# Expert rows weighted in SBUF and added into a DRAM copy of x by accumulating scatters

### Which function is being tuned?

```python
gate_probs = softmax(x @ gate_w + gate_b)
top_v, top_i = top_k(gate_probs, 2)          # two experts for every token
top_w = softmax(top_v)                       # layer 1: top_v / top_v.sum()
for e in range(8):
    ce = sum(where(top_i == e, top_w, 0))    # the token's weight for expert e
    h  = relu(x @ w1[e] + b1[e])             # 256 -> 1024
    ye = h @ w2[e] + b2[e]                   # 1024 -> 256
    out = out + ce[..., None] * ye
```

### What does the change do?

`phase_combine` is gone. The routing stage transposes the pair weights and writes them to `weight_dram`, and copies x to `acc` in DRAM. In every step of the expert stage GpSimd now also gathers the block's 256 weights (two indirect DMAs of 128 numbers of 4 bytes), ScalarE multiplies `res` by them before it goes on to the next block's relus, and the two scatters add into `acc`, where they overwrote rows of `results` before. A scatter waits for the previous block's scatters. Empty slots go to spare rows behind the 2048 tokens. At the end of the stage x is read back from `acc` with statistics taken (first mixture), or `acc` is copied to the output (second). `x_dram` is gone too; the graph layer reads x back from `acc`.

```diff
 # phase_route, sync
+                sp.dma_start(k.weight_dram.rearrange("(r p) o -> r (p o)", p=P), weight_rows[:]).then_inc(w.weight_out, 16)
...
+                sp.dma_start(k.acc[0:N].rearrange("(n p) d -> p n d", p=P), k.x[:]).then_inc(w.acc_in, 16)
+                sp.dma_start(k.acc[N:N + BLK].rearrange("(n p) d -> p n d", p=P), k.x[:, 0:BT, :]).then_inc(w.acc_in, 16)
+                sp.wait_ge(w.weight_out, 16)
 # phase_experts, sync, after the last block
+                sp.wait_ge(res_out[0], 16 * BT * (NB // 2 + 1))
+                sp.wait_ge(res_out[1], 16 * BT * (NB // 2))
+                if out is None:
+                    total = k.acc[0:N].rearrange("(n p) d -> p n d", p=P)
+                    for q in range(QS):
+                        sp.dma_start(k.x[:, FOUR * q:FOUR * q + FOUR, :], total[:, FOUR * q:FOUR * q + FOUR, :]).then_inc(fetched[q], 16)
+                else:
+                    sp.dma_start(out.rearrange("(p n) d -> p (n d)", p=P), k.acc[0:N].rearrange("(p n) d -> p (n d)", p=P)).then_inc(stored, 16)
+                    sp.wait_ge(stored, 16)
 # phase_experts, scalar, the end of a step
                         high_w2(b + 1, 1 - u, past + u, 0, True)
+                    act.wait_ge(weight_in[u], 16 * BT * (past + 1))
+                    for s in range(BT):
+                        act.wait_ge(y_sb, b * BT + s + 1)
+                        nc.scalar.activation(res[:, u, s, :], res[:, u, s, :], ACT.Copy, scale=weight_now[:, u, s:s + 1]).then_inc(res_ready, 1)
 # phase_experts, gpsimd
+                def weigh(b, u):
+                    for s in range(BT):
+                        pool.indirect_dma_start(out=weight_now[:, u, s:s + 1], out_offset=None, in_=k.weight_dram,
+                                                in_offset=bass.IndirectOffsetOnAxis(ap=weight_row[:, u, s:s + 1], axis=0)).then_inc(weight_in[u], 16)
...
+                    if two:
+                        pool.wait_ge(weight_in[u], 16 * BT * past)
+                    nc.gpsimd.tensor_copy(weight_row[:, u, :], k.weight_of[:, ds(b * BT, BT)]).then_inc(weights_picked, 1)
+                    pool.wait_ge(weights_picked, b + 1)
                     if two:
                         pool.wait_ge(res_out[u], 16 * BT * past)
                     nc.gpsimd.tensor_copy(row_now[:, u, :], k.row_of[:, ds(b * BT, BT)]).then_inc(rows_picked, 1)
                     if left >= 2:
                         gather(b + 2, u)
+                    weigh(b, u)
                     pool.wait_ge(rows_picked, b + 1)
-                    pool.wait_ge(y_sb, (b + 1) * BT)
+                    if first:
+                        pool.wait_ge(w.acc_in, 32)
+                    else:
+                        pool.wait_ge(res_out[1 - u], 16 * BT * (past + u))
+                    pool.wait_ge(res_ready, (b + 1) * BT)
...
-                        pool.indirect_dma_start(out=k.results, out_offset=bass.IndirectOffsetOnAxis(ap=row_now[:, u, s:s + 1], axis=0),
-                                                in_=res[:, u, s, :], in_offset=None).then_inc(res_out[u], 16)
+                        pool.indirect_dma_start(out=k.acc, out_offset=bass.IndirectOffsetOnAxis(ap=row_now[:, u, s:s + 1], axis=0),
+                                                in_=res[:, u, s, :], in_offset=None, compute_op=ALU.add).then_inc(res_out[u], 16)
```

More of the change, by code:

```diff
@@ L211, in _ @@
                 g.iota(tile_i[:], pattern=[[1, TOP * NT]], base=0, channel_multiplier=0).then_inc(consts, 1)
-                g.iota(spare_i[:], pattern=[[P, ST]], base=TOP * N + 1, channel_multiplier=1).then_inc(consts, 1)
+                g.iota(spare_i[:], pattern=[[0, NB], [P, BT]], base=N, channel_multiplier=1).then_inc(consts, 1)
                 pool.wait_ge(consts, 8)
@@ L566, in block_norm @@
         tile_ready, pair_ps, pair_sb = k.sem("tile_" + name), k.sem("pair_ps_" + name), k.sem("pair_sb_" + name)
-        w_in, x_away = k.sem("w_in_" + name), k.sem("x_away")
+        w_in = k.sem("w_in_" + name)
         WIN = 5
@@ L577, in _ @@
             sp.dma_start(g.mlp_rows[:, 1], I["L1_gnn_dec_mlp_W"].rearrange("(c p) n -> p c n", p=P)).then_inc(w_in, 16)
-            sp.dma_start(k.x_dram, k.x[:]).then_inc(x_away, 16)
             sp.wait_ge(w_in, 16 * WIN)
-            sp.wait_ge(x_away, 16)
         @block.vector
@@ L607, in expert_weights @@
     w.w2_in = [k.sem(f"w2_in{u}_{name}") for u in range(2)]
+    w.acc_in, w.weight_out = k.sem("acc_in_" + name), k.sem("weight_out_" + name)
     return w
@@ L659, in phase_route @@
         expert_f = sb("expert_f", [P, NB])
+        weight_rows = sb("weight_rows", [TOP * NT, P])
+        ps_w = ctx.enter_context(nc.psum_tensor("ps_w" + name, [TOP * NT, P], F32))
         ps_l = ctx.enter_context(nc.psum_tensor("ps_l" + name, [P, 512], F32))
@@ L664, in phase_route @@
         dve_done, lanes_ready, holder_ps = k.sem("dve_done_" + name), k.sem("lanes_" + name), k.sem("holder_ps_" + name)
+        weight_ready, weight_ps, weight_sb = (k.sem(s + name) for s in ("weight_", "weight_ps_", "weight_sb_"))
         xn_out, at_tile_ready, tile_hot_ready, expert_ready = (k.sem(s + name) for s in ("xn_out_", "at_tile_", "tile_hot_", "expert_"))
@@ L688, in _ @@
                 nc.tensor.matmul(ps_c[:, 1, 0:NT * E], k.ones[:], flat(both[:]), start=True, stop=True).then_inc(count_ps, 1)
+                pe.wait_ge(weight_ready, 1)
+                nc.tensor.transpose(ps_w[:], k.pair_w[:].rearrange("p c n -> p (c n)"), k.ident[:]).then_inc(weight_ps, 1)
                 for c in range(TOP):
@@ L705, in _ @@
                     act.wait_ge(diff_ready, 1)
-                    nc.scalar.activation(k.pair_w[:, :, 1], k.pair_w[:, :, 1], ACT.Exp).then_inc(diff_exp, 1)
+                    nc.scalar.activation(k.pair_w[:, 1, :], k.pair_w[:, 1, :], ACT.Exp).then_inc(diff_exp, 1)
+                act.wait_ge(weight_ps, 1)
+                nc.scalar.activation(weight_rows[:], ps_w[:], ACT.Copy).then_inc(weight_sb, 1)
             @block.vector
@@ L737, in _ @@
                 if layer == 0:
-                    v.tensor_tensor(k.pair_w[:, :, 1], top[:, :, 1], top[:, :, 0], ALU.subtract).then_inc(diff_ready, 1)
+                    v.tensor_tensor(k.pair_w[:, 1, :], top[:, :, 1], top[:, :, 0], ALU.subtract).then_inc(diff_ready, 1)
                     dve.wait_ge(diff_exp, 1)
-                    link(v.tensor_scalar(stat[:], k.pair_w[:, :, 1], 1.0, None, ALU.add))
-                    link(v.reciprocal(k.pair_w[:, :, 0], stat[:]))
-                    link(v.tensor_tensor(k.pair_w[:, :, 1], k.pair_w[:, :, 1], k.pair_w[:, :, 0], ALU.mult))
+                    link(v.tensor_scalar(stat[:], k.pair_w[:, 1, :], 1.0, None, ALU.add))
+                    link(v.reciprocal(k.pair_w[:, 0, :], stat[:]))
+                    v.tensor_tensor(k.pair_w[:, 1, :], k.pair_w[:, 1, :], k.pair_w[:, 0, :], ALU.mult).then_inc(weight_ready, 1)
                 else:
@@ L746, in _ @@
                     link(v.reciprocal(stat[:], stat[:]))
-                    for c in range(TOP):
-                        chain.did(v.tensor_tensor(k.pair_w[:, :, c], top[:, :, c], stat[:], ALU.mult))
+                    link(v.tensor_tensor(k.pair_w[:, 0, :], top[:, :, 0], stat[:], ALU.mult))
+                    v.tensor_tensor(k.pair_w[:, 1, :], top[:, :, 1], stat[:], ALU.mult).then_inc(weight_ready, 1)
                 dve.wait_ge(count_ps, 1)
@@ L802, in _ @@
                 link(v.scalar_tensor_tensor(out=holder[:], in0=ps_i[:, ST:2 * ST], scalar=float(P), in1=token_f[:], op0=ALU.mult, op1=ALU.add))
+                link(v.tensor_scalar(token_f[:], holder[:], -1.0, 0.0, ALU.add, ALU.max))
+                chain.did(v.tensor_copy(k.weight_of[:], token_f[:]))
+                link(v.tensor_scalar(wrap[:], token_f[:], float(N), -float(N), ALU.is_ge, ALU.mult))
+                link(v.tensor_tensor(token_f[:], token_f[:], wrap[:], ALU.add))
+                chain.did(v.tensor_copy(k.token_of[:], token_f[:]))
                 link(v.tensor_scalar(wrap[:], holder[:], 0.0, None, ALU.is_equal))
                 link(v.tensor_tensor(wrap[:], wrap[:], k.spare[:], ALU.mult))
[L806 to L811, removed]
+                link(v.tensor_tensor(k.row_of[:], wrap[:], token_f[:], ALU.add))
             @block.gpsimd
@@ L825, in _ @@
                 sp.wait_ge(xn_out, 64)
+                sp.wait_ge(weight_sb, 1)
+                sp.dma_start(k.weight_dram.rearrange("(r p) o -> r (p o)", p=P), weight_rows[:]).then_inc(w.weight_out, 16)
                 sp.wait_ge(logit_ps, 1)
@@ L838, in split_products, with phase_experts @@
     return nc.tensor.matmul(out, w_lo, x_hi, start=False, stop=stop)
-def phase_experts(k, layer, w):
+def phase_experts(k, layer, w, out=None):
     nc = k.nc
@@ L862, in phase_experts @@
         res = sb("res", [P, 2, BT, D])
+        weight_row, weight_now = sb("weight_row", [P, 2, BT], I32), sb("weight_now", [P, 2, BT])
```

(36 more changed lines are left out.)

### What does the profiler show before the change?

How to read it: one execution, slowest core, us unless ns; L and a number is a source line. 1 busy time by engine, 2 the same in 40 slices (tenths; PEclk the granted TensorE clock), 3 DMA queues, 4 the chain that set the end, 5 groups by cost and what they waited for, 6 DMA issues and landing times. The chain is left out here.

```text
span 1593.2 us, 23312 instructions
## 1 busy us (share of the span) xinstructions
PE 1265.0 (79%) x7645; PEld 978.3 (61%) x7645; DVE 1122.7 (70%) x1791; ACT 956.5 (60%) x1132; POOL 414.9 (26%) x492
## 2 busy tenths in 40 slices
PE   2899999519999997169998995387874569999990
PEld 2879898518999997143343342222222569999990
DVE  3626566476898986526768898466779568889883
ACT  2436364215676764349999992599962146767661
POOL 0000010123454542300111202243412034545433
PEclk9999999658999999589999997799986579999995
DMA  7500000134777782503222130144530257777754
GB/s 293 210 0 1 1 0 0 53 132 161 240 245 240 241 244 92 176 1 128 83 106 105 79 132 0 53 161 156 189 127 1 99 179 239 242 243 246 239 154 165
DMA packets 112289, 217.33 MB, mean 136 GB/s; under 512 B 14936, under 2 KB 86000, under 8 KB 103792
## 3 DMA queue, kind: packets, MB, share of 16 engines
q1 hardware_dynamic: 101248, 191.57, 35.4%
q0 software_dynamic: 8832, 24.13, 4.7%
q10 hardware_dynamic: 2160, 1.02, 0.2%
HBM read 171.01 MB, written 45.68 MB: 136 GB/s over the span
## 5 line engine op out<-in xcount | busy, mean ns | idle before, releaser
L1441 DVE TENSOR_TENSOR edge<-edge,adjT 128x2048 f32<-128x2048 f32 x80 | 186.2, 2331 | 121.0 <-ACT edge L1310 120.7
L970 ACT ACTIVATE hid_x<-ps_hx,b_sb 128x256 f32<-128x256 f32 x368 | 154.2, 472 | 179.0 <-PE ps_hx L838 178.8
L1304 ACT ACTIVATE edge<-f,f_half 128x2048 f32 x104 | 206.6, 1990 | 6.9 <-PE ps_att_enc L1371 6.7
L836 PE MATMUL ps_hx<-rows_hi_x,w_hi_x 128*128 128x256 f32 x736 | 206.3, 280 | 2.8 <-DVE rows_lo_x L995 2.8
L836 PE MATMUL ps_yx<-w_hi_x,hid_hi_x 128*128 128x256 f32 x736 | 207.6, 282 | 0.0
L838 PE MATMUL ps_hx<-rows_hi_x,w_lo_x 128*128 128x256 f32 x736 | 205.9, 280 | 0.0
L837 PE MATMUL ps_hx<-rows_lo_x,w_hi_x 128*128 128x256 f32 x736 | 205.8, 280 | 0.0
L837 PE MATMUL ps_yx<-w_lo_x,hid_hi_x 128*128 128x256 f32 x736 | 203.8, 277 | 0.0
L838 PE MATMUL ps_yx<-w_hi_x,hid_lo_x 128*128 128x256 f32 x736 | 203.7, 277 | 0.0
L1310 ACT ACTIVATE edge<-edge 128x2048 f32<-128x2048 f32 x104 | 196.5, 1893 | 0.0
L1341 POOL COPY near<-xn 128x64 f32<-128x64 f32 (+1 forms) x128 | 85.4, 673 | 346.6 <-PE ps_att_enc L1371 208.5
(11 more groups left out here) (276 smaller groups left out, 2575.9 us busy)
## 6 DMA issues: line engine op xcount, KB each, us to landing
kept_dram<-x SPq DMA_DIRECT2D x24, 1024.0 KB, 3.9
x<-kept_dram SPq DMA_DIRECT2D x24, 1024.0 KB, 4.9
xn<-in_L_ffn_w SPq DMA_DIRECT2D x23, 1024.0 KB, 5.8
xnT<-in_L_ffn_w SPq DMA_DIRECT2D x23, 1024.0 KB, 7.2
xn<-in_L_ffn_W SPq DMA_DIRECT2D x23, 1024.0 KB, 5.9
xnT<-in_L_ffn_W SPq DMA_DIRECT2D x23, 1024.0 KB, 7.5
adj_rows<-in_adj SPq DMA_DIRECT2D x16, 1024.0 KB, 11.2
got_c<-results SPq DMA_DIRECT2D x16, 512.0 KB, 8.3
```

Of the source, the lines that this page charges most:

```text
L836: nc.tensor.matmul(out, w_hi, x_hi, start=start, stop=False)
L970: nc.scalar.activation(hid[:, m, :], ps_h[:, m, :], ACT.Relu, bias=b1_sb[:, u, m:m + 1]).then_inc(hid_full, 1)
L1304: nc.scalar.activation(g.edge[:, c % g.RING, :], g.f1[:, ds(hp * 2 + q, 1), :].rearrange("p o t -> p (o t)"), ACT.Tanh, scale=0.5, bias=g. ...
L1441: v.tensor_tensor(masked, slot, k.adjT[:, j, :], ALU.mult).then_inc(edge_ready, 1)
```

### What were the times without the change?

| What | Value |
|---|---|
| Median time | 1592.94 us |
| Profiled execution, its time and its span | the span is 1593.2 us; its time lies among the three runs, 1591.75 to 1594.32 us |
| PE busy, DVE busy, ACT busy, POOL busy | 1265.0, 1122.7, 956.5, 414.9 us |
| 560 to 583 us (expert stage): PE, DVE, ACT, POOL busy of 23.00 us | 23.00, 20.64, 15.12, 10.73 us |
| Granted TensorE clock and DMA share there | 1.00 and 0.80 |
| Scatter `results<-res_x`, issue to landing, median | 5.4 us |

### Did it help?

Run time went up by 9.0%.

The kernel takes 1736.24 us (median of four runs, 1735.15 to 1737.29) against 1592.51 us (four runs of the kernel before, one more than in the table above): a ratio of 1.0897, 95% interval 1.0882 to 1.0913. It is 143.7 us slower. The profiled execution has a span of 1735.5 us where it had 1593.2 us.

The account below looks back on a forecast made before the run. A circle through each block's weight gathers was to bound the expert stages at 14.7 us a block instead of 11.3: 44 x 3.4 = 150 us lost against 27 us saved, predicting 1715 us, range 1635 to 1795 us.

Parts of the forecast that it names:

- The circle: Expert stages: scatters, row gathers, weight gathers, ScalarE's scaling and next scatters form a loop; 13.3 to 16 us a block, 14.7 taken.
- the issue: GpSimd, each block: first scatter to last row gather's issue 5.0 us, to the last weight gather at about 8 us.
- a lengthening by accumulation: Expert stages: accumulating writes can lengthen the circle, since the weights queue behind them; no size given.
- the landing: Expert stages: the last weight gather lands 3.4 to 6.0 us after about 8 us.
- the loss: Both expert stages: 44 intervals, each 3.4 us longer, cost 150 us.
- the saving: Two combine stages (23.2 and 24.7 us) replaced by a read and a copy, 10 to 12 us each: about 27 us.
- TensorE's clock: Expert stages: TensorE's clock can fall with the gaps; no size given.
- The way to the other side: Weight gathers land in about 2 us, scatters cost no more: block 11.6 us, about 1579 us; chance of faster 0.08.

### Why was the prediction right, and where its sizes were off?

The kernel is 143.7 us slower because every block of the two expert stages waits for its own weights: GpSimd gathers them only after the scatters of the block before and after two row gathers, ScalarE cannot scale or go on to the next relus until they land, and the next scatters wait for ScalarE. ScalarE stands idle for 314 us until weights land, in 44 of the 46 blocks, and the mean block grew from 11.35 to 15.43 us. That this place in the order is the cause, and not the work, was shown by gathering the same weights one block earlier with all else kept: the block fell to 11.72 us, ScalarE's idle time before its scalings by 160 us, and the kernel by 159 us to 1576.9 us, 1% faster than the 1593.9 us that the kernel before took beside it.

**The circle was the forecast's main term, and it is what happened.** It was put at 13.3 to 16 us a block (its terms add up to 13.2 to 15.8), 14.7 taken; it measured 15.43. In one ordinary block (scatters at 565.63 and 580.76 us, 15.13 us apart) it adds up as 10.56 us from the first scatter to the last weight gather's issue, 2.81 us until ScalarE starts on it, and 1.76 us of scaling and hand-over; the means over both mixtures are 10.3, 3.3 and 1.8 us. The forecast had 8 us, 3.4 to 6.0 us and 1.8 us.

So the mis-sized part was the issue. Up to the last row gather's issue it took 6.65 us, where the forecast took 5.0 over from the kernel before: GpSimd spends 1.73 us on an accumulating scatter where a plain one took 1.03 us. From there to the last weight gather's issue it took 3.91 us where about 3 were added: the first weight gather kept GpSimd for 1.92 us, and 1.3 was taken for a gather with its gap. With plain scatters in the same place the block fell by 1.8 us, to 13.67. The forecast named a lengthening by accumulation, since the weights queue behind the writes, but gave it no size and did not say where they queue. It is in GpSimd's issue order and not in the landing: ScalarE started 3.3 us after the last weight gather's issue, in the mean, and 3.7 us with plain scatters.

The sum came as near as it did partly by luck. The issue was too short and the landing, at 4.9 us in the middle, too long, and the loss and the saving were both too small: the loss was put at 150 us and was 180, the saving at 27 us and was 39.

**The saving missed the way into the removed stage.** The read of x with its statistics took 11.8 us and the copy to the output 8.9 us, in place of 23.2 and 24.7 us, which makes 27.3 us: as forecast. Missing was the way into the combine stage. Its loads started 11.7 and 11.6 us after the last block's first scatter; the new reads, which SyncE issues within the expert stage, start 5.7 us after it in both. That is another 12 us, and it is the change of stage, not the landing of the scatters: in the kernel before the last scatters landed 2.4 us after their issue (at 631.05 and 1558.12 us), and the loads started some 8.0 us after that; in the kernel after they landed 3.7 to 3.9 us after their issue (at 720.87 and 1722.88 us), and the reads started within 0.2 us.

**TensorE's clock was named as a risk and did little here.** Between 400 and 600 us its mean granted clock is 0.94 where it was 1.00, but over all blocks the first half of the result stands ready 3.7 us in the mean before ScalarE starts on it, so a TensorE that is late by less than that should cost nothing. With the weight gathers issued ahead of the row gathers, which took 1641.7 us, that slack was 0.9 us in the mean: there TensorE waited 4.57 us for rows in one block, and its clock fell to 0.50.

**The way to the other side that was named** was a block of 11.6 us and a time of 1579 us, if the small gathers landed in about 2 us and scatters cost no more than now. The landing came close, 2.8 us behind the last issue in the block above, and yet that block took over 15 us, because the 10.6 us of issue before it stand in the circle too. That step's condition was put on the wrong part: not a fast landing but an earlier issue gives this time, and with the weights gathered a block ahead the kernel does take 1576.9 us, in blocks of 11.72 us.

**An expectation after the prediction that half failed:** taking the row gathers out of the circle, by issuing the weights ahead of them in the same step, should have given 12.3 us a block and gave 13.23. The rows, asked for later, came too late for TensorE's transposes in some blocks, and in 32 of the 46 the weights still came last, with a median landing of 4.2 us where it had been 3.3.

The Trainium skill (DMA: Bandwidth & Descriptors, "Anatomy of one DMA — SWDGE (gpsimd) path") fits a DMA that GpSimd issues by about 2.0 us and its bytes over 436 GB/s. By that, as an estimate, a weight gather of 512 bytes lands in 2.0 us; the trace has 2.3 to 7.3 us from its issue, median 3.3, the issue of about 1 to 2 us within, so only its shortest come near the fit. What the fit doesn't hold is the work on GpSimd in front of it, 10.6 us here.

The same page ("Rules for kernel authors") asks that an accumulate to bytes which another accumulate may touch waits for that one's semaphore. The kernel's wait for the scatters of the block before follows this rule. With it kept and the weights a block ahead, GpSimd was idle for only 0.17 us before the two scatters looked at (561.34 and 573.16 us), so it cost nothing to speak of there; no run leaves it out.

### What carries over to other kernels?

When a pipeline step gets a new input, ask in which place of the issuing engine's order its request stands: a request that stands behind the consumer's own last output closes a circle, and every issue and landing on it is paid once a block, though no engine is full. Ask for the input one block ahead, before anything is saved on the transfer itself, and see that the issuing engine has room for it: here its own issues then fill the block. Reordering within the step gave back 95 us here where a block ahead gave 159, since what was now last came late in its turn. When a stage is removed, count also the way into it, from its predecessor's last write to its first load.

### What did the runs show of the hardware that was not expected?

- An accumulating indirect scatter of 128 rows of 1 KB takes GpSimd 1.73 us to issue on average; the same instruction without the accumulation takes 1.14 us in the same place (1.03 in the kernel before); these are means over all 92 of each kernel. From issue to landing it took 4.1 us in the median, against 2.9 us with plain scatters in the same place; but plain ones took 5.4 us in the kernel before, and accumulating ones 5.9 us with the weights gathered a block ahead, so the kernel around them matters at least as much.
- Single weight gathers, of 4 bytes in each of 128 rows, took up to 7.3 us to land. One of them kept ScalarE waiting for 12.3 us and made its block 21.1 us long.
- With the weight gathers issued ahead of the row gathers, TensorE stood for 4.57 us in the middle of the expert stage (565.49 to 570.06 us). Its granted clock was 1.00 until 569 us, 0.53 in the last microsecond of the stand, 0.50 for the work from 570 to 575 us, and 1.00 again from 576 us, under work without a gap.
